# Key mask of a cross attention: added by VectorE from a broadcast row in place of a mask matmul

**Profile.** The page is one execution under the profiler, slowest core; times in us unless marked ns, Lnnn a source line. Parts: engine busy times, 40 slices in busy tenths (PEclk is TensorE's granted clock), DMA queues, the critical chain, the costliest instruction groups (busy, mean ns, idle before and its releaser), DMA issues. The chain is left out here.

```text
span 2652.9 us, 51989 instructions
## 1 busy us (share of the span) xinstructions
PE 2244.9 (85%) x16018; PEld 1885.6 (71%) x16142; DVE 1856.1 (70%) x4805; ACT 1673.3 (63%) x5875; POOL 854.4 (32%) x998
## 2 busy tenths in 40 slices
PE   2404999999599999997499974999999899999966
PEld 1203899999477777775189973888888789999744
DVE  5904888888677777776777764999998555555443
ACT  4513888888466666665067764888888655555521
POOL 1363344434222222223165534555554101011010
PEclk9556999999899999998599996999999999999988
DMA  6043000000000000000377762111110000000000
GB/s 229 24 74 100 5 4 6 5 5 4 0 1 0 0 0 0 0 0 16 138 240 247 249 195 55 21 18 18 18 20 10 17 27 4 6 6 6 2 1 32
DMA packets 63321, 119.52 MB, mean 45 GB/s; under 512 B 9676, under 2 KB 50904, under 8 KB 61080
## 3 DMA queue, kind: packets, MB, share of 16 engines
q0 software_dynamic: 25680, 63.84, 9.6%
q1 hardware_dynamic: 37576, 54.90, 5.8%
HBM read 100.43 MB, written 18.28 MB: 45 GB/s over the span
## 5 line engine op out<-in xcount | busy, mean ns | idle before, releaser
L903 ACT ACTIVATE p<-bank,nm 128x128 f32<-128x128 f32 x896 | 319.6, 387 | 72.5 <-DVE nm L1076 72.5
L1227 POOL TENSOR_TENSOR work<-work 128x512 f32<-128x512 f32 x128 | 162.4, 1269 | 518.0 <-DVE work L1056 518.0
L146 PE MATMUL bank<-weights_b_r,qko_r 128*128 128x256 f32 x1792 | 287.6, 289 | 0.0
L146 PEld LDWEIGHTS bank<-weights_b_r,qko_r 128*128 128x128 f32 x1792 | 241.2, 191 | 15.9 <-issue 15.3
L146 PE MATMUL bank<-weights_a_r,qko_r 128*128 128x256 f32 x1280 | 236.5, 308 | 1.4 <-DVE qko_r L1070 1.4
L146 PE MATMUL bank<-weights_a_r,xT_hi 128*128 128x512 f32 (+1 forms) x512 | 204.8, 400 | 9.3 <-DVE xT_lo L1004 4.0
L1076 DVE TENSOR_REDUCE nm<-bank 128x4 f32<-128x512 f32 x256 | 164.9, 686 | 62.0 <-PE bank L760 62.0
L903 ACT ACTIVATION_READ_ACCUMULATOR p<-bank,nm 128x1 f32 x896 | 203.9, 228 | 0.0
L146 PE MATMUL bank<-weights_b_r,xT_hi 128*128 128x256 f32 (+1 forms) x640 | 191.6, 336 | 2.2 <-ACT qko L892 2.2
L146 PEld LDWEIGHTS bank<-weights_a_r,qko_r 128*128 128x128 f32 x1280 | 181.1, 192 | 17.2 <-issue 15.1
L760 PEld LDWEIGHTS bank<-qko 64*128 64x128 f32 x2048 | 125.4, 189 | 53.1 <-issue 52.4
(11 more groups left out here) (490 smaller groups left out, 6576.3 us busy)
## 6 DMA issues: line engine op xcount, KB each, us to landing
moe_out<-work SPq DMA_DIRECT2D x47, 256.0 KB, 2.8
weights_b<-l0a_wg_in SPq DMA_DIRECT2D x1, 2304.0 KB, 10.1
X<-x_in SPq DMA_DIRECT2D x1, 2048.0 KB, 17.4
weights_a<-l0x_wq_in SPq DMA_DIRECT2D x1, 2048.0 KB, 12.4
weights_a<-l0x_wo_in SPq DMA_DIRECT2D x2, 1024.0 KB, 19.1
weights_b<-l0f_wq_in SPq DMA_DIRECT2D x1, 2048.0 KB, 7.7
weights_a<-l0f_wo_in SPq DMA_DIRECT2D x1, 2048.0 KB, 13.9
moe_rows<-X SPq DMA_DIRECT2D x4, 512.0 KB, 3.0
```

Source lines behind the costliest of these rows:

```text
L146: mm = nc.tensor.matmul(out, x, y, start=(first and n == 0), stop=(last and n == len(ops) - 1), **kw)
L903: e = nc.scalar.activation(p_buf(h, a)[:, b, :], PSs[a][:, b * P:(b + 1) * P], ACT.Exp, bias=B.nm[:, j:j + 1], accum_out=B.sums[:, h, j:j ...
L1227: nc.gpsimd.tensor_tensor(B.qr[:, :], B.t1[:, :], B.t2[:, :], ALU.add).then_inc(q_roped.sem, 1)
```

**Old kernel.**

- time, median of 3 runs: 2651.61 us (2649.73 to 2652.86)
- profiled execution: 2654.65 us, span 2652.9 us
- TensorE matmul, busy over the span: 2244.9 us (85%)
- VectorE, busy: 1856.1 us (70%)
- ScalarE, busy: 1673.3 us (63%)
- mask matmuls: 64, median 385 ns each, first and last start 2137.8 and 2495.4 us
- the row for the mask (1x2048, uint8 to bf16, at 8.1 us): 1203 ns on VectorE

**Reference program.**

```python
# text_hidden (16, 128, 256), vision_tokens (16, 128, 128), vision_mask (16, 128) bool
# 16 query heads, 8 key/value heads, head size 128
q = (text_hidden @ Wq)...    # (16, 16 heads, 128, 128)
k = (vision_tokens @ Wk)...  # repeated to 16 heads
v = (vision_tokens @ Wv)...
scores = jnp.einsum('bhtd,bhsd->bhts', q, k) / scale
scores = jnp.where(vision_mask[:, None, None, :], scores, -jnp.inf)
attn = jnp.nan_to_num(jax.nn.softmax(scores, axis=-1), nan=0.0)
out = jnp.einsum('bhts,bhsd->bhtd', attn, v)...
return out @ Wo              # then residual and layer norm
```

**Patch.** The pass on TensorE and the small row on one partition go. At the start of the stage a DMA now broadcasts all 16 mask rows to 128 partitions, and VectorE turns them into float32 rows of 0 or the large negative number. In each step VectorE adds the tile's row to the four heads of the score bank, in place, waits for that, and then takes the maximum as before.

```diff
@@ SyncE, at the start of the stage
+            if masked:
+                sp.dma_start(mask_rows, dram["mask"].partition_broadcast(P)).then_inc(mask_in.sem, 16)
             load_ctx(0, "ctxT", cT_raw, cT_in)
@@ TensorE, score()
                         mm = nc.tensor.matmul(PS[:, b * P:(b + 1) * P], B.qT[:, h % 2, b * P:(b + 1) * P], kT,
-                                              start=(qn or b == 0), stop=qn, skip_group_check=True)
-                    if masked:
-                        tile = i if g >= 2 else i - 1
-                        mm = nc.tensor.matmul(PS[:, :].rearrange("p (b k) -> p b k", b=4), chip.ones_b[0:1, :],
-                                              chip.kmask[0:1, tile, :].unsqueeze(1).broadcast_to([1, 4, P]),
-                                              start=False, stop=True, skip_group_check=True)
+                                              start=True, stop=True, skip_group_check=True)
@@ VectorE, maxima()
                 dve.wait_ge(*scored(s - 1))
+                if masked:
+                    tile = i if g >= 2 else i - 1
+                    nc.vector.tensor_tensor(by_head(PS[:, :]), by_head(PS[:, :]),
+                                            key_mask[:, tile, :].unsqueeze(1).broadcast_to([P, 4, P]), ALU.add).then_inc(key_masked.sem, 1)
+                    dve.wait_ge(*key_masked(s - 1))
                 nc.vector.tensor_reduce(B.nmr[:, 0:4], by_head(PS[:, :]), AX.X, ALU.max, negate=True).then_inc(nmax_raw.sem, 1)
@@ VectorE, at the start of the stage
+            if masked:
+                dve.wait_ge(*mask_in(16))
+                nc.vector.tensor_scalar(key_mask.rearrange("p t k -> p (t k)"), mask_rows, -NEG, NEG, ALU.mult,
+                                        ALU.add).then_inc(mask_made.sem, 1)
+                dve.wait_ge(*mask_made(1))
@@ VectorE, at the start of the program
-            nc.vector.tensor_scalar(chip.kmask[0:1, :, :].rearrange("p t k -> p (t k)"), chip.mask8[0:1, :], -NEG, NEG,
-                                    ALU.mult, ALU.add)
```

More of the change, by code:

```diff
@@ L249, in cross_attention @@
     cT_raw, c_raw = (B.t1k, B.t2k) if qn else (B.cT_raw, B.c_raw)
+    x1 = chip.X1[:, :, :].rearrange("p t d -> p (t d)")
+    key_mask = x1[:, 0:T * P].rearrange("p (t k) -> p t k", t=T)
+    mask_rows = x1[:, T * P:T * P + T * P // 4].bitcast(U8)
+    key_masked, mask_in, mask_made = k_sq, chip.cleared, chip.zeros
     def first_tile(i):
@@ L508, in low_pT, with maxima @@
                 nc.vector.tensor_tensor(B.pT2[1], PPT[:, :], B.pT2[0].bitcast(F32), ALU.subtract).then_inc(pT_ready.sem, 1)
-            def maxima(s, g):
+            def maxima(s, i, g):
                 h = (g - 2) % N
                 dve.wait_ge(*scored(s - 1))
+                if masked:
[3 more added lines that the diff above has]
+                    dve.wait_ge(*key_masked(s - 1))
                 nc.vector.tensor_reduce(B.nmr[:, 0:4], by_head(PS[:, :]), AX.X, ALU.max, negate=True).then_inc(nmax_raw.sem, 1)
@@ L566, in step @@
                     if on(2):
-                        maxima(s, g)
+                        maxima(s, i, g)
                     if on(1):
@@ L665, in cross_attention @@
     else:
-        made.update({coef: G})
+        made.update({coef: G, key_masked: G, mask_in: 16, mask_made: 1})
     for signal, k in made.items():
@@ L2930, in program @@
         chip.anyk = sb("anyk", [P, T, 4])
-        chip.kmask = sb("kmask", [1, T, P], BF16)
         chip.tables = {n: (sb(f"{n}_cos", [P, w]), sb(f"{n}_sin", [P, w]), sb(f"{n}_mask", [P, GW], BF16))
```

**After the run.** Run time went down by 0.99%.

The changed kernel takes 2625.8 us (median of 4 runs, 2621.56 to 2628.02) against 2652.03 us for the kernel before in 4 runs: a ratio of 0.9901 (95% interval 0.9883 to 0.9918), some 26 us less. The forecast was 2634 us. The profiled execution took 2625.51 us.

A forecast was written before the change was run, and what follows sets the result against it. The prediction took TensorE, busy throughout the last cross attention, as the bound: 2651.6 us, less 20 for the mask pass, plus 2 for the stage's ends, gives 2634 us, range 2626 to 2643.

The forecast's parts named there:

- TensorE as the limit, the add hidden: Last cross attention: TensorE sets the pace; VectorE goes from 3.4 to about 4.1 us in a step of some 5.4.
- The slot of the pass: Each of 64 steps loses 0.31 us, from mask pass to the transposes' weight load: 20 us leave the span.
- upper bound: If the mask pass also held up what stands before it, 0.4 us a step come back, 26 us.
- The 0.23 us marked as issue: Part of the 0.31 us before the transposes' weight load, which might belong to the transposes' waits and stay.
- lower bound: If the issue gap belongs to the transposes' waits and stays, only some 0.2 us a step come back, 13 us.
- The ends of the stage: Mask load and conversion before VectorE's first maximum, and the bare add in the last steps, lose 1 to 3 us together.
- The sum for the stage: 20 us gained from the mask pass, less 2 us lost at the stage's start and last steps.
- The slack of the chain: Between division and transposes, 2.1 us less 0.9 for the add and 0.3 for the shorter step leave about 0.9 us.
- the 2.1 us read before: Room in the kernel before from the division's end at 2304.70 to the next transposes, which need it, at 2306.82.
- The strongest case for a slower kernel: TensorE waits for the probabilities; 0.69 less 0.31 us enters each of 64 steps, 24 us, for 2676 us; slower 0.05.

**Why the prediction was right in its direction and short in its size.**

**Main cause.** TensorE sets the pace of this stage, and the mask pass stood in its queue in each of 64 steps. With the pass gone a step takes 5.25 us instead of 5.71. Two runs show that this is the pass and nothing else of the change: with the add kept and the pass put back the step was 5.71 us again and the kernel took 2657.75 us (2654.38 us for the kernel before on the same chip); with both left out it was 5.25 us and 2622.56 us.

**TensorE as the limit, the add hidden: right.** The prediction said that VectorE would not become the limit. In the middle of the stage TensorE is busy for 200 of 200 us, and taking the add away leaves the step at 5.25 us.

**The slot of the pass: the step that failed.** The prediction took 0.31 us for a step, the distance from the start of the mask pass to that of the next weight load, and 64 x 0.31 = 20 us; its upper bound, should the pass also hold up what stands before it, was 0.4 us. The pass took 0.46 us out of a step; with neither pass nor add the stage was 28.6 us shorter (380.8 to 352.2 us), 0.45 us for each of 64 steps. The slot left out what a pass does to its neighbours. What stands before it was indeed held up, as in the upper bound: the mask pass started 0.1 us later behind the scores than the transposes do without it (0.99 against 0.89 us after the scores' start). No variant held what comes behind: the transposes took 0.06 us longer to hand over (0.42 against 0.36 us). The 0.23 us marked as issue ahead of the transposes' weight load, which the lower bound of 0.2 us a step let stay, went with the pass.

**What the 0.46 us are made of.** With the same pass over all 128 rows of the array the step was 5.46 us and the kernel took 2635.93 us (2654.38 before): 0.21 us remain of the pass (5.46 less 5.25), and 0.25 us belonged to its having one row among passes with 128. With one row and a quarter of the columns the step was 5.56 us: 0.15 us for 384 columns, an estimated 0.20 us for 512 and so no more than with 128 rows. The columns cost less than half of the 0.46 us, and the larger part is a fixed cost that comes with the change from 128 rows to one and back. Around the one-row pass the weight loads start with their own pass, and around the 128-row pass they start under the one ahead.

For the first part, the 128-row mask pass of 512 columns was followed after 0.22 us, at the full granted clock. The Trainium skill, "TensorE: Matmul & The Clock Gate", section "Back-to-back issue gap", gives N / 2.4 + 2.5 ns as the warm gap of an isolated matmul, some 216 ns for 512 columns, and 131 ns as measured in a sustained stream. The trace agrees with the first of these and not with the second.

For the second, the Trainium skill, "TensorEngine Tiling (Array Packing)", section "Tiling Modes", says that changing the tiling mode drains TensorE. The runs agree as far as they go: the rows call the one-row pass a tile of 1\*128 between tiles of 128\*128, and it costs 0.25 us more than the same pass as 128\*128. Whether the array is drained or only the weight load is held back, they don't tell apart.

**The ends of the stage: right in kind, too small.** The prediction put 1 to 3 us on the start of the stage and its last steps. With the add left out the stage was 4.7 us shorter, 2.0 us in its first steps and 2.8 us in its last. In the last steps TensorE waited 0.79 and 0.65 us for VectorE where without the add no wait is marked, and behind these waits its granted clock fell to a mean of 0.57 of full speed for 4 us. That made the passes there 1.25 us longer, a cost of the clock that the prediction didn't have. In the run with both pass and add the clock stayed at full speed there, and the stage was 3.1 us longer than that of the kernel before: so the add alone costs about the upper end of the 1 to 3 us. Each of these readings is from one trace. The load and conversion of the mask rows cost nothing that shows: the conversion ran from 2124.82 us for 1.23 us, and the first scores started only at 2131.22 us, 9.2 us after the first transpose of x, against 9.1 us in the kernel before and 9.1 us in the run with neither pass nor add, which keeps the load and the conversion.

**The sum for the stage.** 28.6 us for the pass less 4.7 us at the ends is the 23.9 us that the stage lost; the forecast had 20 less 2. The whole kernel gained 26.2 us by the medians. The rest is within scatter: in the profiled pair the changed kernel's stage begins 5.1 us earlier, but a run with the same code ahead of the stage began it at 2128.1 us, later than the kernel before at 2127.1 us. Removing the 1.2 us conversion at the start of the program brought nothing that shows.

**The slack of the chain: overrated.** The prediction left 0.9 us between the division and the transposes that need its result. In the changed kernel the division ends at 2279.18 and 2284.25 us and the transposes' loads start at 2279.23 and 2284.44: 0.05 and 0.19 us. The step became 0.46 us shorter instead of 0.31, the add took 0.72 us up to the maximum, it starts 0.55 us after the transposes where the maximum started 0.14 us after them (it queues behind the subtraction of the context product, which now follows the division), and the 2.1 us read before came from a step that is 0.2 us longer, with two transposes of x in it. The strongest case for a slower kernel, a chain that TensorE waits for in each step, was closer than it was given.

**What to carry to other kernels.**

Where one engine is busy throughout, a pass is worth the change in the period of the whole step and not its own slot: compare the distances between its neighbours with those of a place where the same kinds of pass stand among passes of the same shape. The kernel before had such a place. In its first cross attention, which has no mask, the scores were followed after 0.81 us (409.76 to 410.57 us) and the transposes after 0.36 (404.95 to 405.31 us), against 0.99 and 0.42 us in the masked stage. That would have made the pass an estimated 0.18 + 0.31 + 0.06 = 0.55 us; the order of the passes differs there, and 0.46 was measured. A one-row matmul among 128-row ones, with its own tile shape, cost twice what its columns did here, so the shape of a small pass is worth a look as much as its length. Work moved to an engine with idle time is free in the steady part only as long as its chain fits in the step; here it fits with 0.05 to 0.2 us to spare, so a further shortening of TensorE's step should meet VectorE's chain, which no run tested. Look at the granted clock of a tail in which TensorE waits: here it fell behind the waits, and the passes there took 1.25 us longer.

**What the runs showed of the hardware that was not expected.**

A mask product over 128 rows was cheaper than over one row: 0.21 against 0.46 us of the step with the same 512 columns. The weight load of the next pass ran under it (started 0.22 us ahead of its pass), and the mask's own load ran 0.11 us ahead of its pass.

The time from the scores to a one-row pass (0.99 us from start to start) was the same for 512 and for 128 columns, against 0.89 us for a 128-row pass.

GpSimd's copy of x (128x256), off the path, took 0.87 us in the changed kernel when it ran under VectorE's division (copy from 2309.99 us, division from 2309.91 us), against 0.40 us in the kernel before, where VectorE stood idle beside it. No run tests what links the two.
